# One of eight slots' products moved from Vector to Scalar in the second layer of a graph network

### What is the reference?

```python
w_m = (efeat @ W_msg + b_msg).reshape(E, 16, 16)
w_a = (efeat @ W_attn + b_attn).reshape(E, 16, 16)
h_src = feat[src][:, :, None]
e1 = w_m * h_src                       # the products
e2 = w_a * h_src
seg_max = segment_max(e2, dst)
ex = exp(e2 - seg_max[dst])
denom = segment_sum(ex, dst)
ft = segment_sum(e1 * ex / denom[dst], dst).sum(axis=1)
```

### What was edited?

Scalar multiplies slot 3 of each tile by the source row: 16 activations per tile, one for each source channel, each over 32 elements of `pw`, with the channel's value as its scale. They stand at the head of Scalar's turn. Vector's second product covers slot 2 alone, 512 elements where it had 1,024. A new semaphore `fourth_used` tells GpSimd (which reuses the source rows), TensorE (which reuses the PSUM bank for slot 7) and Scalar's mask that slot 3 is done.

```diff
+            fourth_used = sem("l1_fourth_used")
...
                         wait(g, w_used, 2 + H * (n - 3) if not isinstance(n, int) or n >= 4 else 0)
+                        wait(g, fourth_used, n - 3)
...
                     last, now, ahead = tile(t, q, -1), tile(t, q, 0), tile(t, q, 1)
+                    if ahead:
+                        n, b, r = ahead
+                        wait(act, b_summed, n - 3)
+                        act.wait_ge(w_made, J * n + 4)
+                        act.wait_ge(x_in[b % 4], 16 * J * (2 * r + b // 4 + 1))
+                        for c in range(D):
+                            ins = act.activation(work[:, b % 4, 3, c, :, :].rearrange("p a o -> p (a o)"), pw[:, 3, 2 * D * c:2 * D * (c + 1)],
+                                                 ACT.Identity, scale=xg[:, b % 4, 3, c:c + 1])
+                        ins.then_inc(fourth_used, 1)
...
                             if i % 2 == 0:
                                 act.wait_ge(w_used, 2 + H * n + i // 2 + 1)
+                            if i == 3:
+                                act.wait_ge(fourth_used, n + 1)
...
                             wait(pe, w_used, H * n + i // 2 + 1)
+                        if i == 7:
+                            pe.wait_ge(fourth_used, n + 1)
                         pe.matmul(pw[:, i % 4, :], et[:, b % 2, i, :], w99[:, :],
...
                     v.wait_ge(w_made, J * n + i + 2)
-                    v.tensor_tensor(work[:, b % 4, i:i + 2, :, :, :].rearrange("p j i a o -> p (j i) (a o)"),
-                                    pw[:, i % 4:i % 4 + 2, :].rearrange("p j (i c) -> p (j i) c", i=D),
-                                    xg[:, b % 4, i:i + 2, :].rearrange("p j i -> p (j i)").unsqueeze(2).to_broadcast([GP, 2 * D, 2 * D]),
+                    k = 1 if i == 2 else 2
+                    v.tensor_tensor(work[:, b % 4, i:i + k, :, :, :].rearrange("p j i a o -> p (j i) (a o)"),
+                                    pw[:, i % 4:i % 4 + k, :].rearrange("p j (i c) -> p (j i) c", i=D),
+                                    xg[:, b % 4, i:i + k, :].rearrange("p j i -> p (j i)").unsqueeze(2).to_broadcast([GP, k * D, 2 * D]),
                                     ALU.mult).then_inc(w_used, 1)
```

### What does the profiler show before the change?

One profiled execution on the slowest core, in us unless ns is written; L12 is line 12 of the kernel. 1 busy time (PEld: TensorE's weight loads), 2 busy tenths in 40 slices (PEclk: granted clock), 3 DMA queues, 4 the chain that ended last, 5 costly groups with the idle time before them and its releaser, 6 DMA issues. The chain is left out here.

```text
span 5742.9 us, 67980 instructions
## 1 busy us (share of the span) xinstructions
PE 4032.0 (70%) x16467; PEld 1919.2 (33%) x16615; DVE 4921.3 (86%) x8216; ACT 2497.8 (43%) x4550; POOL 4204.2 (73%) x3896
## 2 busy tenths in 40 slices
PE   1078787777777878857777777777777777777760
PEld 1044444444444444423333332333223333333220
DVE  5277777777877777779999999999999999999986
ACT  1022222222222222226666666666666666666643
POOL 6577777777777777547777777777777777777735
PEclk6599999999999999979999999999999999999995
DMA  4133333333333333212222222222222222222213
GB/s 140 38 77 77 77 77 77 77 77 77 78 76 78 77 77 76 61 29 77 78 76 76 75 76 75 75 74 75 75 75 75 75 77 76 74 74 74 75 66 107
DMA packets 362615, 434.55 MB, mean 76 GB/s; under 512 B 180947, under 2 KB 268270, under 8 KB 362327
## 3 DMA queue, kind: packets, MB, share of 16 engines
q0 software_dynamic: 140032, 187.51, 14.4%
q1 hardware_dynamic: 222551, 246.69, 13.4%
HBM read 214.05 MB, written 219.80 MB: 76 GB/s over the span
## 5 line engine op out<-in xcount | busy, mean ns | idle before, releaser
L1060 POOL DMA_INDIRECT xg<-x1tab,edge x1712 | 1874.9, 1095 | 578.8 <-issue 516.1
L680 POOL DMA_INDIRECT bg<-btab,mt x1568 | 1680.8, 1072 | 479.2 <-issue 476.7
L1138 PE MATMUL ps<-work,ident 128*128 128x512 f32 x3424 | 1725.1, 627 | 324.4 <-DVE work L1233 236.1
L813 PE MATMUL pagg<-ohh,stt 128*128 128x512 bf16 x4557 | 1655.0, 401 | 341.8 <-DVE ohh L733 341.7
L814 PE MATMUL pagg<-ohh,stt 128*128 128x270 bf16 x4704 | 1374.8, 292 | 127.5 <-DVE ohh L733 118.5
L1190 DVE TENSOR_TENSOR work<-pw,xg 128x1024 f32<-128x1024 f32 x856 | 992.4, 1210 | 71.7 <-PE pw L1132 43.4
L1138 PEld LDWEIGHTS ps<-work,ident 128*128 128x128 f32 x3424 | 645.0, 198 | 947.8 <-issue 773.6
L1132 PE MATMUL pw<-w,et 99*128 99x512 bf16 x1712 | 560.9, 420 | 513.4 <-DVE work L1190 512.0
L1109 ACT ACTIVATE work<-work,mt 128x256 f32<-128x256 f32 x1712 | 775.7, 500 | 224.2 <-DVE work L1190 207.6
L813 PEld LDWEIGHTS pagg<-ohh,stt 128*128 128x128 bf16 x4704 | 483.0, 103 | 1132.6 <-DVE ohh L733 523.8
L776 ACT CAST joined<-rest 128x256 bf16<-128x256 f32 x196 | 79.7, 407 | 1571.5 <-DVE rest L703 1571.5
(11 more groups left out here) (244 smaller groups left out, 3443.7 us busy)
## 6 DMA issues: line engine op xcount, KB each, us to landing
ssum<-state SPq DMA_DIRECT2D x214, 512.0 KB, 2.7
smax<-state SPq DMA_DIRECT2D x214, 256.0 KB, 2.8
etab<-joined SPq DMA_DIRECT2D x389, 102.0 KB, 2.4
xg<-x1tab,edge POOLq DMA_INDIRECT x1712
bg<-btab,mt POOLq DMA_INDIRECT x1568
e<-in_edge_attr_dram SPq DMA_DIRECT2D x392, 32.0 KB, 2.1
edge<-etab,mt POOLq DMA_INDIRECT x428
e<-in_edge_attr_dram SPq DMA_DIRECT2D x392, 16.0 KB
```

The costliest lines, as they stand in the source:

```text
L680: g.indirect_dma_start(bg[:, h, i, :], None, btab, bass.IndirectOffsetOnAxis(ap=mt[:, h, 0, i:i + 1], axis=0)).then_inc(gathered[h], 16)
L813: pe.matmul(pagg[:, 0, :], w, ohh[:, h, i, 0:CUT], start=False, stop=False, skip_group_check=True)
L1060: g.indirect_dma_start(xg[:, b % 4, i, :], None, x1tab, bass.IndirectOffsetOnAxis(ap=edge[:, b, i, EW - 1:EW], axis=0)).then_inc(x_in[b % ...
L1138: return pe.matmul(ps[:, i // G4, :], ident[:, :], work[:, b % 4, i, :, :, :].rearrange("p i a o -> p (i a o)"), start=False, stop=i % G4 ...
```

### How long did it take before?

| | before |
|---|---|
| profiled execution, time | 5744.73 us |
| its span | 5742.9 us |
| Vector (DVE) busy | 4921.3 us, 86% |
| GpSimd (POOL) busy | 4204.2 us, 73% |
| TensorE (PE) busy | 4032.0 us, 70% |
| Scalar (ACT) busy | 2497.8 us, 43% |
| small Scalar instructions: copy of 128x8 (L783), activation of 128x128 (L791) | 202 ns, 306 ns (means) |

### What happened to the run time?

Faster: a run takes 1.6% less time than it did.

The changed kernel takes 5655.89 us (median of 4 runs, 5651.65 to 5657.37) against 5745.42 us before: ratio 0.9842, 95% interval 0.9825 to 0.9859. It is faster by 90 us, about three times the gain that was forecast. The profiled execution took 5655.31 us, its span is 5653.6 us.

The account below looks back on a forecast made before the run. Vector's own instruction order was taken to set the second layer's 13.87 us tile, with GpSimd's 13.75 us floor close behind. From 5745.42 us, 214 x 0.78 x 0.17 = 28 us off gave 5,717 us, range 5,675 to 5,752.

Parts of the forecast that it names:

- the factor 0.78: Second layer: share of the 214 tiles taken to gain; in about 37 of 169 the fourth product already waits 1.2 us.
- the sum 214 x 0.78 x 0.17 = 28 us: Second layer, whole gain: 214 tiles, the share 0.78 of them free, each gaining 0.12 to 0.2 us, taken as 0.17.
- 37 of 169 tiles: Second layer: tiles whose fourth product already waits 1.2 us for the matmuls of slots 6 and 7; nothing kept there.
- Most of the product's saving would turn into a stall: Vector's second product loses 0.53 us; the fourth waits for slots 6 and 7, so about 0.2 us is kept.
- Scalar's instructions would hide: Scalar's 16 instructions, 3.2 to 4.9 us, mostly fit its 4.2 us per tile of waiting for TensorE's sums.
- GpSimd as a floor of 13.75 us per tile: Second layer: ten gathers plus idle time that only issue explains take 13.75 us per tile, untouched by the change.

### Why the prediction had the direction right and the size wrong

The forecast was 5,717 us, with 5,675 to 5,752 as the range; the kernel took 5655.89 us.

**Main cause of the 90 us.** Vector's turn in the second layer became 0.18 us shorter per tile (13.877 to 13.694 us where nothing disturbs it), which is worth 38 us by itself over 210 of the layer's 214 tiles. Another 55 us come from TensorE, whose clock falls to half in some tiles, and these slow tiles take 14.94 us: there were 74 of them, and at the new tile length there are 19, so their extra time went from 78.8 to 23.5 us. (A start that is 4 us later brings the sum to 90.) Three measurements show it. With 160 elements taken out of other Vector operations, and nothing moved to Scalar, the kernel before took 5645.06 us, with a 13.70 us tile and 15 slow tiles. With Scalar's 16 instructions added and Vector's work left whole it took 5749.31 us, with 13.87 us and 75 slow tiles. With TensorE's idle time filled by matmuls that nobody reads, the kernel before took 5673.36 us at an unchanged 13.87 us per tile, with one slow tile.

**The step that failed** is the factor 0.78 in the sum 214 x 0.78 x 0.17 = 28 us. The prediction took 37 of 169 tiles to be held up by late matmuls, reckoned that these tiles would gain nothing, and kept their number. For the tiles that were undisturbed before, the sum is sound: 136 x 0.183 = 25 us. A tile that stays slow gained nothing: 14.94 us in the mean before and 14.93 us after. But the number of slow tiles was not a constant. It fell by 55, and each of these took 14.94 - 13.69 = 1.25 us less: 69 us, for which the sum had no term. Even before the change the share was larger than was taken, 74 of 210 tiles; 37 is the number of Vector's waits for these matmuls between 3000 and 5400 us, where 58 tiles were slow. The number was read as a property of the work, where the trace around 4500 us has TensorE at 0.50 of its clock after 2.25 us of idle time. In the traces before and after, the clock falls so in every slow tile and in no other.

The Trainium skill, "TensorE: Matmul & The Clock Gate", section "What's actually happening", says that the array's clock drops to half when the engine has been idle and comes back when it is busy. The trace agrees, with 0.50 after the idle stretch and 1.00 again a few microseconds later, though most tiles here have nearly the same idle time (2.19 us) and keep the full clock.

**Most of the product's saving would turn into a stall: right.** The prediction took 0.53 us off the second product and expected to keep about 0.2 us; 0.18 us is kept. The four products took 4.61 us and take 4.43 us, because the fourth waits for two matmuls that end 3.17 us after the first product's start now and 3.18 us before. TensorE sums another slot ahead of them, and the second product's end is not what they wait for.

**Scalar's instructions would hide: right.** Sixteen together take 2.95 us in the trace, less than the 3.2 to 4.9 us reckoned, and Scalar's wait for TensorE's sums shrank from 711.4 to 201.2 us in 2,400 us. Leaving them out altogether gave 5645.49 us, 10 us less in another session, with the same 13.69 us tile. The Trainium skill, "VectorE: DVE Perf Modes", section "The TRN2 errata", gives Scalar 172 cycles plus one per element at 1.2 GHz from PSUM, an estimate of 170 ns for 32 elements. The trace agrees with that as the distance from one to the next: (2.95 - 0.34) / 15 = 0.174 us, while a single one lasts 338 ns.

**GpSimd as a floor of 13.75 us per tile: it is not one.** The prediction added up GpSimd's busy time and the idle time put down to issue, per tile, and took the sum as fixed. The undisturbed tile went to 13.69 us, and the sum was then 13.64 us, without a wait for Vector. With TensorE's idle time filled, where GpSimd waits for no engine either, it was (1511.1 + 422.1 + 361.8 + 105.4) / 173.1 = 13.87 us, which is again Vector's tile. The sum went with Vector's turn, and the length of single gathers differs with what Vector does beside them. Four from GpSimd's timeline in that kernel, the first two beside Vector's products from PSUM, the third beside its multiplication within `work` (4002.89 to 4005.23 us), the fourth at that one's end and beside the maxima behind it:

```profile
4000.86 0.94 POOL L1060 DMA_INDIRECT xg<-x1tab,edge  x1 [0.30 <-issue]
4002.11 0.94 POOL L1060 DMA_INDIRECT xg<-x1tab,edge  x1 [0.30 <-issue]
4003.36 1.55 POOL L1060 DMA_INDIRECT xg<-x1tab,edge  x1 [0.30 <-issue]
4005.22 1.44 POOL L1060 DMA_INDIRECT xg<-x1tab,edge  x1 [0.30 <-issue]
```

In the changed kernel's shorter tile the third one takes 1.37 us. What lengthens a gather was not tested, nor how short a tile GpSimd can follow.

**What stays open** is what decides in which tile the clock falls. With TensorE's idle time the same, 2.19 us, the count goes with the length of the undisturbed tile: 74 and 75 at 13.87 us, 19 and 16 at 13.69 us. The length alone does not settle it: with Vector padded back to 13.88 us the changed kernel had 106 slow tiles and took 5809.09 us, where 74 tiles and the old time were expected, and with a smaller pad, at 13.79 us, it had 62 and took 5731.81 us. The pads also lengthened the idle time, to 2.37 and 2.28 us. At a tile of 13.87 to 13.88 us, with Scalar's instructions in both, there were 75 slow tiles with 2.19 us of idle time and 106 with 2.37 us, so the longer idle time may be the reason for the surplus. But the padded kernel has the short second product besides, and its slow tiles are longer (15.19 against 14.94 us), which may bring the next one sooner; no run takes these apart.

### What carries over to other kernels?

Where an engine's granted clock is below 1.00 over a stretch, look for the single periods of the loop that are longer, count them, and ask what ran before the clock fell; an average of waits per tile hides that the tiles are of two kinds, and that the share of the slow kind can move. In this loop, which leaves TensorE idle for 2.2 us in each turn, an undisturbed turn 1.3% shorter made the 210 turns 3.1% shorter (2992.9 to 2899.2 us), so a small gain or loss found by moving work was no measure of the work moved. Here eight unread matmuls in the idle time took 1.3% off the kernel before, without any work being moved.

### What the hardware did that was not expected

The time moved far more than the work per tile: tiles of 13.69, 13.79 and 13.88 us, by padding alone, gave 5655.89, 5731.81 and 5809.09 us, so 0.19 us of Vector work per tile (40 us over 210 tiles) cost 153 us. The pads stood where they lengthened TensorE's idle time as well.

The pairs of slow tiles are nearly periodic. In the kernel before most begin 85.3 us apart, six tiles; in the changed kernel, after the first 100 us of the layer, 317 to 386 us, some 25 tiles.

Scalar waits about 2 us, with no releaser shown, once in eight tiles; the loop's body holds eight tiles. Scalar's timeline in the changed kernel:

```profile
4522.25 2.95 ACT L1090 ACTIVATE work<-pw,xg 128x32 f32<-128x32 f32 x16 [1.99 <-issue]
4533.85 2.95 ACT L1090 ACTIVATE work<-pw,xg 128x32 f32<-128x32 f32 x16
...
4632.02 2.95 ACT L1090 ACTIVATE work<-pw,xg 128x32 f32<-128x32 f32 x16 [2.21 <-issue]
```

At the same time the profile page's queue for instructions went from 22 to 146 packets (0.18 to 1.19 MB). Both go with the added instructions: with the 16 left out the queue has 22 packets and the wait is gone, and with the 16 writing to a tile that nothing reads it has 146, with a wait of 2.17 us. That Scalar's longer loop body is fetched anew in each turn fits both, but is not shown. The wait costs nothing visible here: the tiles around 4522 us are 13.69 us long.
